# The carried rows of the first edge stage as two 16-bit halves in place of one 32-bit operand

**Trace summary.** The page is one execution under the profiler, slowest core; times in us unless marked ns, Lnnn a source line. Parts: engine busy times, 40 slices in busy tenths (PEclk is TensorE's granted clock), DMA queues, the critical chain, the costliest instruction groups (busy, mean ns, idle before and its releaser), DMA issues.

```text
span 1364.9 us, 26414 instructions
## 1 busy us (share of the span) xinstructions
PE 1214.3 (89%) x6504; PEld 644.4 (47%) x6505; DVE 975.7 (71%) x2161; ACT 831.0 (61%) x1401; POOL 904.2 (66%) x725
## 2 busy tenths in 40 slices
PE   4999999989999959999999999998455549999997
PEld 3655555545455525555555455554112225555554
DVE  7899989977778615888886566663666627777774
ACT  4478787857666613444443555554555528888886
POOL 0067778746666553777777466665588648888887
PEclk9999999999999979999999999999777769999999
DMA  8777777777888656787787576776699956888873
GB/s 274 255 234 230 230 247 231 246 265 147 164 167 189 125 125 214 245 251 240 242 254 254 141 128 124 129 135 92 128 215 205 173 157 215 254 266 256 256 251 98
DMA packets 120986, 274.80 MB, mean 201 GB/s; under 512 B 12944, under 2 KB 12944, under 8 KB 120926
## 3 DMA queue, kind: packets, MB, share of 16 engines
q1 hardware_dynamic: 90462, 202.50, 46.4%
q0 software_dynamic: 30464, 71.58, 28.9%
HBM read 152.37 MB, written 121.66 MB: 201 GB/s over the span
## 4 chain that ended last, share of the span: by engine, by line
PE 53%; issue 13%; DVE 12%; DMA 10%; ACT 5%; POOL 4%; SPq 1%; DVEq 1%; ACTq 0%; POOLq 0%
PE psZ L1506 39%; DMA acc<-oring 5%; PE psZ L1594 4%; PE psT L1544 4%; PE psT L1582 3%; POOL acc L796 3%; DMA xring<-acc,edge_ring 2%; DVE edge_ring L1291 2%; DVE nmean L1313 2%; DVE oring L1365 2%; ACT edge_ring L893 1%; PE psS L1494 1%; SPq L467 1%; ACT actT L851 1%; DMA acc<-edge_ring,index 1%
## 5 line engine op out<-in xcount | busy, mean ns | idle before, releaser
L1506 PE MATMUL psZ<-node_w,actT 128*128 128x512 f16 x2880 | 664.9, 381 | 8.5 <-DVE actT L1321 6.3
L1506 PEld LDWEIGHTS psZ<-node_w,actT 128*128 128x128 f16 x2880 | 280.6, 98 | 304.4 <-DVE actT L1321 12.2
L851 ACT ACTIVATE actT<-psT 128x512 f16<-128x512 f32 x336 | 199.0, 592 | 242.3 <-PE psT L1544 226.5
L1324 DVE TENSOR_TENSOR actT<-psT,actT 128x512 f16<-128x512 f32 x256 | 176.3, 689 | 202.1 <-ACT actT L851 202.0
L1506 PE MATMUL psZ<-rel_w,actT 128*128 x1152 | 267.5, 382 | 6.1 <-ACT edge_ring L962 4.2
L654 POOL DMA_INDIRECT acc<-edge_ring,index x96 | 155.6, 1621 | 135.6 <-ACT edge_ring L962 71.0
L1506 PEld LDWEIGHTS psZ<-rel_w,actT 128*128 128x128 f16 x1152 | 110.6, 98 | 125.2 <-issue 14.7
L962 ACT ACTIVATE edge_ring<-psZ 128x512 f32<-128x512 f32 x96 | 57.3, 597 | 144.1 <-PE psZ L1594 111.4
L1620 PE MATMUL psZ<-combined,basis 128*128 128x512 f16 x160 | 54.7, 505 | 54.8 <-DVE combined L1419 38.6
L1321 DVE SCALAR_TENSOR_TENSOR actT<-psT,actT 128x512 f16<-128x512 f32 x80 | 54.8, 685 | 60.1 <-ACT actT L851 59.4
L759 POOL TENSOR_TENSOR gring<-gring,bias 128x1024 f32<-128x1024 f32 x40 | 94.8, 2371 | 3.8 <-DMA acc<-edge_ring,index 3.6
(11 more groups left out here) (181 smaller groups left out, 2121.5 us busy)
## 6 DMA issues: line engine op xcount, KB each, us to landing
rel_w<-acc SPq DMA_DIRECT2D x60, 516.0 KB, 4.9
acc<-zeros SPq DMA_DIRECT2D x41, 516.0 KB, 4.8
acc<-oring SPq DMA_DIRECT2D x40, 516.0 KB, 5.4
acc<-oring SPq DMA_DIRECT2D x40, 512.0 KB, 2.8
xring<-acc SPq DMA_DIRECT2D x40, 512.0 KB
xring<-in_x SPq DMA_DIRECT2D x40, 448.0 KB
gring<-in_x SPq DMA_DIRECT2D x40, 448.0 KB
gring<-acc SPq DMA_DIRECT2D x20, 516.0 KB, 5.2
```

What stands on the lines that cost most here:

```text
L851: sc.activation(actT[:, k % 2, 0, :], psT[:, k % 2, :], ACT.Relu if pp is C else ACT.Copy)\
L1324: ins = v.tensor_tensor(actT[:, s, 1, :], psT[:, s, :], actT[:, s, 0, :], ALU.subtract)
L1506: last = pe.matmul(psZ[:, k % ZS, :], actT[:, s, part, c * P:(c + 1) * P], weights(half, c), start=(c == 0 and part == 0 and half == 0), s ...
```

**Timings so far.**

- time before, median of 3: 1370.91 us (1368.7 to 1372.34)
- the profiled execution's own time: 1366.67 us
- its span: 1364.9 us
- busy share: TensorE / VectorE / ScalarE / GpSimd: 89% / 71% / 61% / 66%
- first edge pass, products of the first to the last tile: about 301 to 487 us
- TensorE busy from 400 to 420 us: 19.90 of 20 us, granted clock 1.00
- VectorE, ScalarE, GpSimd busy from 400 to 420 us: 16.41, 13.15, 11.81 of 20 us
- L1594, the carried product, both edge passes: 144 records, 592 ns each, 73.5 us

**Reference program.**

```python
def _rel_graph_conv(h, src, dst, etypes, norm, basis, comp, bias, loop_w, apply_relu):
    hb = jnp.einsum('nd,bdo->bno', h, basis)
    coef = comp[etypes]
    m = coef[:, 0, None] * hb[0][src]
    for b in range(1, basis.shape[0]):
        m = m + coef[:, b, None] * hb[b][src]
    m = m * norm[:, None]
    agg = jax.ops.segment_sum(m, dst, num_segments=n)
    out = agg + bias + h @ loop_w
    ...

h = jnp.maximum(_layernorm(x, axis=-1), 0.0)
x = x + _L0_gnn_ref(h, src, dst, ...)      # two _rel_graph_conv
h = jnp.maximum(_layernorm(x, axis=-1), 0.0)
x = x + _L1_gnn_ref(h, edge_index, W, b)   # x @ W.T + b, normalized segment sum, relu
```

**Change tried.** In the first edge pass alone (`Bp`) the row of the tile before is also written as a high 16-bit half, by a second ScalarE activation from PSUM, and a low one, by a VectorE subtraction, both into a free part of `oring`. `mix` is written as 16-bit, and the carried product becomes two 16-bit products with the same `mix` in place of one with 32-bit operands. `msgs` is still written in 32-bit for the indirect DMA. ScalarE waits once, at the first tile, for the stores that used `oring`.

```diff
--- before.py
+++ after.py
@@ -173,12 +173,14 @@
         gring = sb("gring", [P, XS, GT, WIDE], F32)
         oring = sb("oring", [P, OS, GT, WIDE], F32)
         scaled_bias = basis[:, 0, :, :]
+        row_parts = oring[:, 0, 0, 0:D].bitcast(F16).rearrange("p (h d) -> p h d", h=2)
 
 
         rows = xring[:, :, :, :].rearrange("p s g d -> p (s g) d")
         edge_ring = sb("edge_ring", [P, 2 * MS * WIDE], F32)
         msgs = edge_ring[:, MS * WIDE:2 * MS * WIDE].rearrange("p (s d) -> p s d", s=MS)
         mix = sb("mix", [P, 2, P], F32)
+        mix_halves = [mix[:, n, 0:P // 2].bitcast(F16) for n in range(2)]
 
         act = sb("act", [P, 2, D], F32)
         actT = sb("actT", [P, 2, 2, D], F16)
@@ -318,6 +320,8 @@
         pairs_kept = sem("pairs_kept")
         crossed = sem("crossed")
         carried = sem("carried")
+        row_high = sem("row_high")
+        row_low = sem("row_low")
         rows_hi = sem("rows_hi")
         rows_lo = sem("rows_lo")
         halved = sem("halved")
@@ -961,6 +965,12 @@
                                                          + (k - 1 - parity - MS) // PAIR + 1))
                     sc.activation(msgs[:, (k - 1) % MS, 0:D], psZ[:, (k - 1) % ZS, :], ACT.Copy, scale=1.0 / SCALE)\
                       .then_inc(evac_s, 1)
+                    if ep is Bp and k % CHAIN:
+                        if isinstance(t, int) and t == 0:
+                            for s in range(OS):
+                                sc.wait_ge(stored[s], 16 * (ep.number + 1) * (NT // GT // OS))
+                        sc.activation(row_parts[:, 0, :], psZ[:, (k - 1) % ZS, :], ACT.Copy, scale=1.0 / SCALE)\
+                          .then_inc(row_high, 1)
                 h = i * U + k + 1
                 if ep is not Fp and inside(h, ep.tiles):
                     split_high(ep, h, k + 1)
@@ -1388,6 +1398,10 @@
 
             def edge_step(ep, i, k):
                 layernorm = ep.ln0 is not None
+                if ep is Bp and k > 0 and k % CHAIN and inside(i * U + k, ep.tiles):
+                    v.wait_ge(row_high, (i * (U // CHAIN) + k // CHAIN) * (CHAIN - 1) + k % CHAIN)
+                    v.tensor_tensor(row_parts[:, 1, :], msgs[:, (k - 1) % MS, 0:D], row_parts[:, 0, :], ALU.subtract)\
+                     .then_inc(row_low, 1)
                 a = i * U + k + 4
                 n = i * U + k + 3
                 if layernorm and inside(n, ep.tiles):
@@ -1445,7 +1459,7 @@
                     split_low_of_matrix(2, slice(k, k + 1), 1 + KC + k + 1)
                 if ep is not Fp and 0 <= k < U and k % CHAIN != CHAIN - 1 and inside(i * U + k, ep.tiles):
                     wait(v, product, ep.tile0 + i * U + k if not isinstance(i, int) or i * U + k > 0 else 0)
-                    v.tensor_scalar(mix[:, (k + 1) % 2, :],
+                    v.tensor_scalar(mix_halves[(k + 1) % 2] if ep is Bp else mix[:, (k + 1) % 2, :],
                                     crossed_rows[k % 2][:, bass.ds(i * (U // PAIR) + k // PAIR, 1), :]
                                     .rearrange("p n j -> p (n j)"), SCALE, None, ALU.mult).then_inc(carried, 1)
                 if ep is Bp and not isinstance(i, int):
@@ -1590,6 +1604,12 @@
 
                     def carry():
                         pe.wait_ge(carried, ep.number * CARRIES + (i * (U // CHAIN) + k // CHAIN) * (CHAIN - 1) + k % CHAIN)
+                        if ep is Bp:
+                            pe.wait_ge(row_low, (i * (U // CHAIN) + k // CHAIN) * (CHAIN - 1) + k % CHAIN)
+                            for half in range(2):
+                                last = pe.matmul(psZ[:, k % ZS, :], mix_halves[k % 2], row_parts[:, half, :],
+                                                 start=False, stop=(half == 1))
+                            return last
                         pe.wait_ge(evac_s, ep.evac0 + t)
                         return pe.matmul(psZ[:, k % ZS, :], mix[:, k % 2, :], msgs[:, (k - 1) % MS, 0:D],
                                          start=False, stop=True)
```

**Effect.** Change in run time: +0.75%.

The changed kernel takes 1379.06 us (median of 6 runs, 1377.68 to 1384.04) against 1370.93 us (6 runs, 1368.7 to 1372.34): ratio 1.0075, 95% interval 1.0055 to 1.0095. The ratios in this text are estimates of their own and not quotients of the medians: the medians differ by 8.1 us, the ratio makes it 10.3. The two profiled executions lie 11.0 us apart (spans of 1375.9 and 1364.9 us).

A forecast was written before the change was run, and what follows sets the result against it. TensorE was taken to set the pace before; after, TensorE waits for low rows behind VectorE's subtraction. Twelve fours of tiles at 15.8 us against 14.9 cost 10 us, taken as +8: 1379 us, range 1361 to 1389.

The forecast's parts named there:

- twelve times 0.9: First layer's edge stage: four tiles take 15.8 us against about 14.9 now; twelve such fours cost 10 us more.
- 2 us were taken off by judgement: After the stage's 10 us: degree counting may add a little, shorter overlaps may take some back; taken as +8 us.
- Each carry gives back 0.44 us, 15.8 us if TensorE stayed the limit.: TensorE, edge stage: two 16-bit products take 0.43 us against 0.87 for the 32-bit carry; 36 carries give 15.8 us.
- The strongest other side that was named: VectorE's and ScalarE's work overlaps the earlier tile, TensorE keeps pace, most of 15.8 us won: near 1358 us; faster 0.23.
- The second copy on ScalarE ends 1.35 us after the product, the subtraction 2.05.: From the last tile's product end: first copy to 0.7 us, second to 1.35, VectorE's subtraction to 2.05.
- The low rows are ready at 4.35 us in place of 2.8.: VectorE: low rows of the tile after next come behind the subtraction and 2.3 us of remaining step, at 4.35 us.
- 8.15 was forecast: Two tiles: low rows at 4.35 us, then some 3.8 us more on TensorE with the queue's gaps.
- Four tiles take 15.8 us against 14.9, twelve fours 10 us.: Edge stage: 8.15 us for two tiles, an uncarried one in the second pair; 15.8 against three of 3.9 and one of 3.2.
- a little: Degree counting on VectorE in the middle of the edge stage may add a little; no size given.

**Why the prediction was right, and which of its steps was not.**

**Main cause.** The change makes the kernel 8.1 us slower (ratio 1.0075) because of the subtraction that it puts on VectorE, which works in order: 0.69 us more in three steps of four, at their head, and behind a wait for ScalarE's second copy. With the subtraction left out and all else but the low half kept the kernel took 1369.38 us, with it 1379.06. With the subtraction working on fixed operands, and so without the wait, it took 1373.76: 4.4 us of the loss are VectorE's time and 5.3 the wait with the true operands. There was no gain to set against it, because GpSimd's scatters held the stage at the old pace even where nothing was added: with the two 16-bit products alone the kernel took 1368.79 us against 1370.08 before (ratio 0.9993).

**The time.** Forecast were 1379 us, 8 us more; measured are 1379.06, 8.1 more. The agreement to 0.1 us is luck: the stage's own loss was sized at 10 us (its terms, twelve times 0.9, give 10.8), where its first to last evacuation took 12.05 us more, and 2 us were taken off by judgement. The ratio puts the measured loss at 10.3 us, and the two profiled executions lie 11.0 us apart.

**"Each carry gives back 0.44 us, 15.8 us if TensorE stayed the limit."** The 0.44 us is borne out by the trace (0.86 us of the chain for the old carry, 0.43 for the new). The step that failed is the premise behind the sum, that TensorE alone set the pace. Inside a chain of four tiles GpSimd's scatters came 3.2 us apart, and the next chain's first one 6.0 us after the last, for the landing of that one: 15.6 us in all, and the stage's four tiles took 15.6 to 16.0. The shorter products alone therefore brought 1.3 us, within the noise. They brought 12.0 us (1364.41 to 1352.40) only where every second chain added into a second table, so that no chain's first scatter waited for the last landing of the chain before. The strongest other side that was named, 1358 us if VectorE and ScalarE overlapped, was out of reach: 1368.79 is what no added work at all gives.

**"The second copy on ScalarE ends 1.35 us after the product, the subtraction 2.05."** In the trace the evacuation starts at 386.82, about 0.2 us behind the product's end as before, the copy ends at 387.90 and the subtraction at 388.63: 1.3 and 2.0. The subtraction was sized 0.65 us by its neighbours and took 0.69. The Trainium skill, page "VectorE: DVE Perf Modes", section on the TRN2 errata, gives (N+151)/0.96 ns for a 32-bit `tensor_tensor` add, 691 ns for 512 columns. The trace agrees, with a median of 693 ns, though one operand here is 16-bit.

**"The low rows are ready at 4.35 us in place of 2.8."** They were ready at 390.68, 4.1 us after the product's end. The direction holds, the size was 0.3 us high: the subtraction ended as forecast, and the rest of VectorE's step took 2.05 us behind it (388.63 to 390.68), not 2.3. TensorE waited 0.60 us for them, until 390.82. Two tiles then took 8.31 us (386.82 to 395.13), where 8.15 was forecast.

**"Four tiles take 15.8 us against 14.9, twelve fours 10 us."** Both levels were too low. 14.9 is right for the first eight tiles of the kernel before (29.76 us), but in the next 32, where VectorE also counts degrees, four tiles took 15.6 to 16.0 before and 16.8 to 17.1 after (halves of the times for eight). The difference was 1.2 us a four there and 1.5 in the first eight tiles, not 0.9; the last seven tiles won 0.5 us. From first to last evacuation that is 12.05 us, not 10. The next pass began 7.9 us later, less than that, as the stage's start in the two profiles differed by 2.9 us the other way. The degree counting, "a little" in the forecast, was more than that on TensorE: for its results, which come late on VectorE behind the subtraction and its wait, TensorE stood idle 5.3 us from 305 to 485 us, beside 4.9 for the low rows, the only wait that was forecast. The products of the kernel before have neither wait. How much of the loss would go without the counting was not tried.

**ScalarE.** The forecast counted the second copy as a delay ahead of VectorE and not as a load. That fits where the scatters held the pace: the copy alone added nothing (1369.38 against 1368.79 us). But the copy is why putting the subtraction later in VectorE's step won only 2.6 us (1376.50), with intervals that overlap a little: ScalarE writes the high half of the next tile behind the copy as well, and VectorE's idle time moved from one wait to the other (34.2 us there).

**Through GpSimd's chain, or by itself?** By itself. With the wait for a landing lifted, the changed kernel still took 1375.14 us and the same 34 us for eight tiles, where the kernel before took 1364.41 and 32, and the products alone 1352.40 and 30. So the copy and the subtraction together cost 22.7 us there. How much of this the copy would cost alone was not tried, and the split of 4.4 and 5.3 us holds only with the scatters' wait in place.

**What to carry to other kernels.**

An engine that is 97% busy need not be the only limit: before counting a saving on it, look for a second chain with the same period, here GpSimd's scatters with a wait for a landing every fourth tile, and check by a run that does only the saving part. An operation on an in-order engine costs its time and its wait, and both fall on everything behind it in the step, as far as the step has no slack left; look at what is next in line, not at who reads its result. Where the operation waits for an engine that feeds the rest of the step too, moving it only moves the wait.

**What the runs showed of the hardware.**

- A scatter that adds into DRAM (128 rows of 512) held GpSimd 1.59 us and landed 5.1 to 6.9 us from its start in the chain of waits; with the gather of 0.99 us and two gaps of 0.30 a tile costs GpSimd 3.2 us at least. The Trainium skill, page "DMA: Bandwidth & Descriptors", section "Rules for kernel authors", says that an accumulating DMA reads its destination and writes it later, and that another write in between is lost, so one waits for the earlier DMA's semaphore. No run here shows such a loss. The price of that wait is what the runs show: each chain's first scatter came 6 us after the one before it, and the products' gain rose from 1.3 to 12.0 us when it was lifted.
- A stage that starts with rows gathered ahead can run above its steady pace for a while: the products alone ran the first eight tiles in 27.67 us and the fifth eight in 33.75. The rows are gathered into a ring of eight tiles, and that lead was used up: VectorE waited 15.5 us for gathers, in a stage where the kernel before shows no such wait.
